# Setup's tables taken in turn behind their own matmuls, a shorter chain of small instructions, and one eviction ahead of the tall high parts

## The diff under test

Four edits. (1) In the chain of small instructions some waits between independent instructions are dropped, and each step of the sine's polynomial becomes one fused instruction. (2) The products of setup signal one by one; for each, ScalarE makes two scaled copies out of psum and VectorE turns that product's table, instead of all three tables at once. ScalarE instead of VectorE makes the high parts of Grow. (3) TensorE does the matmuls for the statistics of set 0 between and behind the products and those of set 1 in turn 0 of the loop; other work of VectorE (statistics of channels 4 to 7, set 1, mixw) comes after the tables. (4) In ScalarE's loop `rows_out(k, 1)`, the second eviction of a chunk, stands ahead of `tall_hi`.

```diff
-            link(V.tensor_scalar(acc, z, fact[6], fact[5], ALU.mult, ALU.add))
-            for f in fact[4::-1]:
-                link(V.tensor_tensor(acc, acc, z, ALU.mult))
-                link(V.tensor_scalar(acc, acc, f, None, ALU.add))
-            link(V.tensor_tensor(acc, acc, z, ALU.mult))
+            link(V.tensor_scalar(acc, z, fact[6], None, ALU.mult))
+            for f in fact[5::-1]:
+                link(V.scalar_tensor_tensor(acc, acc, f, z, ALU.add, ALU.mult))
...
# ScalarE
-            root_of_variance1(0)
+            act.wait_ge(S["setup_v"], 3)
+            for j in range(3):
+                act.wait_ge(S["setup_mm"], j + 1)
+                A.activation(part_tmp[:, 4 * j, :], psum[:, j, 0:256], ACT.Copy, scale=sc[:, 12 + j // 2:13 + j // 2])
+                A.activation(part_tmp[:, 4 * j + 1, :], psum[:, j, 0:256], ACT.Copy, scale=sc[:, 14 + j // 2:15 + j // 2])\
+                    .then_inc(S["setup_t"], 1)
+                if j == 1:
+                    root_of_variance1(0)
+            def rows_table_hi(j):
+                act.wait_ge(S["sum_ready"], j + 1)
+                A.activation(Grow[:, 0, j], g_rows[j], ACT.Copy, scale=ROW_SCALE / G_SCALE).then_inc(S["grow_hi"], 1)
+            rows_table_hi(0)
...
                 if n == 0:
+                    rows_table_hi(1)
                     full_table_hi()
...
+                if chunk_at(n, -2) is not None:
+                    rows_out(chunk_at(n, -2), 1)
                 if tall_at(n, 1) is not None:
                     tall_hi(tall_at(n, 1))
-                if chunk_at(n, -2) is not None:
-                    rows_out(chunk_at(n, -2), 1)
...
# VectorE (turned: the six instructions of one table; summed: its two last)
+            turned(0)
+            mean1(0)
+            turned(1)
+            summed(0)
+            link(summed(1))
+            var1(0)
+            V.tensor_tensor(g_sum, parts[:, 0, :], parts[:, 1, :], ALU.add).then_inc(S["sum_ready"], 1)
+            scale1(0)
+            turned(2)
+            summed(2).then_inc(S["sum_ready"], 1)
+            rows_table_lo(0)
+            rows_table_lo(1).then_inc(S["g_ready"], 1)
+            for m in range(4, 8):
+                channel_stats(m)
...
+            spread1(1)
...
# TensorE
-            for s in range(2):
-                sum1(s, 0)
-                sum1(s, 1)
+            pe.wait_ge(S["g_ready"], 1)
+            for j, r, tables in ((0, 0, (0,)), (1, 0, (1,)), (2, 1, (0, 1))):
...
+                ins.then_inc(S["setup_mm"], 1)
+                if j:
+                    sum1(0, j - 1)
             pe.wait_ge(S["g_ready"], 2)
...
+                if n == 0:
+                    sum1(1, 0)
+                    sum1(1, 1)
```

More of the change, by code:

```diff
@@ L125, in frft_conv_kernel @@
         wmax = sb("wmax", [P, 3])
-        names = """consts_in dft_in mats_in w_in setup_p setup_v setup_a setup_mm g_ready parts_done gcol_hi gcol_lo gcol_ready gfull_hi gfull_lo gfull_ready sum_ready mid_ready mid_in link
+        names = """consts_in dft_in mats_in w_in setup_p setup_v setup_a setup_mm g_ready gcol_hi gcol_lo gcol_ready gfull_hi gfull_lo gfull_ready sum_ready setup_t grow_hi mid_ready mid_in link
             st1_bn st1_v st1_p st1_read st1_a link1 norm_done fold_first fold_done raw_hi raw_lo
@@ L230, in frft_conv_kernel, with table_work @@
         g_rows = [full.rearrange("p (i n) -> p i n", i=2) for full in (g_sum, parts[:, 2, :])]
+        def table_work(j):
+            return [part_tmp[:, 4 * j + n, :] for n in range(4)] + [parts[:, j, 0:256], parts[:, j, 256:512]]
         def minus_im(j):
@@ L491, in _ @@
             A.activation(grid[:, 1, :], grid[:, 1, :], ACT.Sin).then_inc(S["setup_a"], 1)
-            root_of_variance1(0)
+            act.wait_ge(S["setup_v"], 3)
[10 more added lines that the diff above has]
+            rows_table_hi(0)
             def full_table_hi():
-                act.wait_ge(S["sum_ready"], 1)
                 for k, rows in enumerate(g_rows):
@@ L720, in _ @@
             link(V.tensor_scalar(sc[:, 2:3], a, PI, None, ALU.mult))
-            link(V.tensor_scalar(y[:, 0:1], sc[:, 2:3], 0.5, None, ALU.mult))
+            V.tensor_scalar(y[:, 0:1], sc[:, 2:3], 0.5, None, ALU.mult)
             link(V.tensor_scalar(y[:, 1:2], sc[:, 2:3], 0.25, None, ALU.mult))
+            V.tensor_scalar(sc[:, 3:4], y[:, 0:1], -1.0, PI, ALU.mult, ALU.add)
             link(V.tensor_scalar(y[:, 2:3], y[:, 1:2], -1.0, HALF_PI, ALU.mult, ALU.add))
+            V.tensor_scalar(sc[:, 3:4], sc[:, 3:4], PI_LOW, None, ALU.add)
             link(V.tensor_scalar(y[:, 2:3], y[:, 2:3], HALF_PI_LOW, None, ALU.add))
-            link(V.tensor_scalar(sc[:, 3:4], y[:, 0:1], -1.0, PI, ALU.mult, ALU.add))
-            link(V.tensor_scalar(sc[:, 3:4], sc[:, 3:4], PI_LOW, None, ALU.add))
             link(V.tensor_tensor(y[:, 0:1], y[:, 0:1], sc[:, 3:4], ALU.min))
@@ L729, in _ @@
             fact = [-1 / 6, 1 / 120, -1 / 5040, 1 / 362880, -1 / 39916800, 1 / 6227020800, -1 / 1307674368000]
-            link(V.tensor_scalar(acc, z, fact[6], fact[5], ALU.mult, ALU.add))
-            for f in fact[4::-1]:
-                link(V.tensor_tensor(acc, acc, z, ALU.mult))
-                link(V.tensor_scalar(acc, acc, f, None, ALU.add))
-            link(V.tensor_tensor(acc, acc, z, ALU.mult))
+            link(V.tensor_scalar(acc, z, fact[6], None, ALU.mult))
+            for f in fact[5::-1]:
+                link(V.scalar_tensor_tensor(acc, acc, f, z, ALU.add, ALU.mult))
             link(V.tensor_tensor(acc, acc, y, ALU.mult))
+            th, kk = grid[:, 0, :], grid[:, 1, :]
+            V.tensor_scalar(th, th, PI, None, ALU.mult)
             link(V.tensor_tensor(acc, acc, y, ALU.add))
+            V.tensor_scalar(sc[:, 6:7], acc[:, 0:1], float(W), None, ALU.mult)
+            V.tensor_scalar(sc[:, 8:9], acc[:, 0:1], 1e-12, None, ALU.add)
             link(V.reciprocal(sc[:, 4:5], acc[:, 2:3]))
+            V.reciprocal(sc[:, 7:8], sc[:, 6:7])
+            V.reciprocal(sc[:, 9:10], sc[:, 8:9])
             link(V.tensor_tensor(sc[:, 5:6], acc[:, 1:2], sc[:, 4:5], ALU.mult))
[L739 to L746, removed]
+            V.tensor_scalar(th[:, 0:2], th[:, 0:2], sc[:, 5:6], 1.0 / W, ALU.mult, ALU.mult)
+            V.tensor_scalar(th[:, 4:260], th[:, 4:260], sc[:, 5:6], 1.0 / W, ALU.mult, ALU.mult)
             link(V.tensor_scalar(th[:, 2:4], th[:, 2:4], sc[:, 7:8], None, ALU.mult))
@@ L770, in _, with turned, summed, rows_table_lo @@
             spread1(0)
-            dve.wait_ge(S["setup_v"], 3)
+            rc, rs = cos_[:, 4:260], sin_[:, 4:260]
+            rows = g_rows
+            def turned(j):
+                t0, t1, ur, ui, gr, gi = table_work(j)
+                dve.wait_ge(S["setup_t"], j + 1)
+                V.scalar_tensor_tensor(ur, psum[:, j, 256:512], sc[:, 14 + j // 2:15 + j // 2], t0, ALU.mult, ALU.add)
+                link(V.scalar_tensor_tensor(ui, psum[:, j, 256:512], sc[:, 12 + j // 2:13 + j // 2], t1, ALU.mult, ALU.subtract))
+                V.tensor_tensor(gr, ur, rc, ALU.mult)
+                V.tensor_tensor(t1, ui, rs, ALU.mult)
+                V.tensor_tensor(gi, ui, rc, ALU.mult)
+                link(V.tensor_tensor(t0, ur, rs, ALU.mult))
+            def summed(j):
+                t0, t1, ur, ui, gr, gi = table_work(j)
+                V.tensor_tensor(gr, gr, t1, ALU.add)
+                return V.tensor_tensor(gi, gi, t0, ALU.subtract)
+            def rows_table_lo(j):
+                dve.wait_ge(S["grow_hi"], j + 1)
+                return V.scalar_tensor_tensor(Grow[:, 1, j], rows[j], ROW_SCALE / G_SCALE, Grow[:, 0, j], ALU.mult, ALU.subtract)
+            turned(0)
[12 more added lines that the diff above has]
+                channel_stats(m)
+            dve.wait_ge(S["link1"], LINKS1)
+            spread1(1)
             dve.wait_ge(S["mats_in"], 48)
@@ L774, in _ @@
             link(V.tensor_scalar(mixw[:, 1, :], mixw[:, 1, :], -2.0 / float(np.pi), None, ALU.mult))
[L775 to L815, removed]
             def middle_tables():
@@ L986, in _ @@
                     pad_tall(tall_at(n, 2))
-                if (set_at(n, -5) or 0) > 1:
+                if set_at(n, -5):
                     mean1(set_at(n, -5))
-                if set_at(n, -4):
+                if n == 1:
+                    var1(1)
+                if (set_at(n, -4) or 0) > 1:
                     var1(set_at(n, -4))
@@ L1040, in _ @@
             T = nc.tensor
[L1042 to L1048, removed]
             mixed = [0]
@@ L1169, in tall_part @@
                     ins.then_inc(S["tall_mm"], 1)
-            for s in range(2):
-                sum1(s, 0)
-                sum1(s, 1)
+            pe.wait_ge(S["g_ready"], 1)
+            for j, r, tables in ((0, 0, (0,)), (1, 0, (1,)), (2, 1, (0, 1))):
+                terms = [(t, k) for t in tables for k in range(2)]
+                for t, k in terms:
```

(5 more changed lines are left out.)

## The computation

```python
def _frft_1d(x, a):
    a = jnp.clip(a, EPS_A, 2.0 - EPS_A)
    ...
    c1 = jnp.exp(-1j * PI * n ** 2 * tan_a2 / N)
    c2 = jnp.exp(-1j * PI * n ** 2 / (N * sin_a))
    y = jnp.fft.ifft(jnp.fft.fft(x * c1, axis=-1) * c2, axis=-1)
    y = y * c1 / jnp.sqrt(jnp.abs(sin_a) + 1e-12)
    return jnp.fft.fftshift(y, axes=-1)
...
x = x + _L0_conv_ref(_gn(x), L0_conv_alpha, L0_conv_w)   # |Y|, angle(Y)/pi, mixed by w
x = x + _L1_conv_ref(_gn(x), L1_conv_weight)             # 5x5 convolution, reflect padding
```

## The kernel as it stood

| what | before |
|---|---|
| median of 3 runs | 1790.62 us (1789.93 to 1791.49) |
| the profiled execution: its time, its span | 1789.91 us, 1787.9 us |
| busy share: PE, DVE, ACT, POOL | 94%, 74%, 71%, 73% |
| chain that ended last: PE, DVE, ACT, issue | 68%, 14%, 10%, 6% |
| first matmul of the main loop starts | 47.14 us |
| first tall matmul starts | 1653.99 us |

### One profiled run, no edit

How to read it: one execution, slowest core, us unless ns; L and a number is a source line. 1 busy time by engine, 2 the same in 40 slices (tenths; PEclk the granted TensorE clock), 3 DMA queues, 4 the chain that set the end, 5 groups by cost and what they waited for, 6 DMA issues and landing times.

```text
span 1787.9 us, 24686 instructions
## 1 busy us (share of the span) xinstructions
PE 1674.3 (94%) x8209; PEld 847.5 (47%) x8209; DVE 1321.2 (74%) x1805; ACT 1277.2 (71%) x1755; POOL 1299.3 (73%) x1100
## 2 busy tenths in 40 slices
PE   2889999988998899999999999999999999998999
PEld 1334434444553455555555555555554544443444
DVE  7687878789888999777789999778789844443222
ACT  1488888877888899777778999777778972223431
POOL 1477777767777898878777889878777883335873
PEclk8999999999999999999999999999999999999999
DMA  4122223278764246777743346777632359973431
GB/s 135 43 78 100 89 89 106 84 271 290 268 222 137 94 141 231 247 250 261 273 135 124 124 137 243 257 262 255 232 111 85 117 186 336 353 256 113 140 128 65
DMA packets 224669, 315.85 MB, mean 177 GB/s; under 512 B 17648, under 2 KB 158496, under 8 KB 224544
## 3 DMA queue, kind: packets, MB, share of 16 engines
q1 hardware_dynamic: 224544, 314.28, 51.8%
HBM read 179.11 MB, written 134.74 MB: 176 GB/s over the span
## 4 chain that ended last, share of the span: by engine, by line
PE 68%; DVE 14%; ACT 10%; issue 6%; POOL 2%; DMA 0%; ACTq 0%; SPq 0%; POOLq 0%; DVEq 0%
PE psum L1143 22%; PE psum L1099 12%; PE psum L1088 12%; PE psum L1122 11%; PE psum L1167 7%; ACT L574 3%; ACT Z L549 2%; DVE trf L839 2%; DVE pol L862 2%; PE psum L1110 2%; DVE bst L674 1%; ACT pol L574 1%; DVE Z L833 1%; ACT sq L563 1%; ACT trf L575 1%
## 5 line engine op out<-in xcount | busy, mean ns | idle before, releaser
L1143 PE MATMUL psum<-conv_in,convw 128*128 128x512 f16 x2205 | 497.6, 381 | 11.2 <-DVE Gfull L885 7.2
L1099 PE MATMUL psum<-Grow,split 128*128 128x512 f16 x1536 | 365.5, 389 | 44.0 <-DVE Z L833 36.8
L1143 PEld LDWEIGHTS psum<-conv_in,convw 128*128 128x128 f16 x2205 | 213.1, 97 | 288.5 <-issue 38.4
L449 POOL TENSOR_TENSOR sq<-sq,pol 128x512 f32<-128x512 f32 x128 | 171.2, 1338 | 146.2 <-ACT sq L570 146.2
L1099 PEld LDWEIGHTS psum<-Grow,split 128*128 128x128 f16 x1536 | 150.6, 101 | 237.4 <-issue 71.8
L1122 PE MATMUL psum<-Gcol,Z 128*128 128x254 f16 (+1 forms) x2064 | 259.4, 273 | 0.2 <-issue 0.2
L1088 PE MATMUL psum<-arena,mixw 128*128 128x512 f32 x512 | 240.3, 597 | 12.0 <-issue 11.1
L833 DVE TENSOR_TENSOR Z<-psum,Z 128x1024 f16<-128x1024 f32 x128 | 156.1, 1220 | 124.7 <-ACT Z L549 124.6
L1110 PE MATMUL psum<-Gfull,Z 128*128 128x512 f16 x1008 | 225.8, 381 | 6.7 <-DVE trf L839 5.7
L1122 PEld LDWEIGHTS psum<-Gcol,Z 128*128 128x128 f16 x2064 | 201.4, 98 | 59.8 <-issue 28.0
L412 POOL TENSOR_TENSOR conv_in<-x1t,conv_in 128x520 f16<-128x520 f32 x147 | 198.7, 1380 | 30.1 <-ACT conv_in L587 30.1
(11 more groups left out here) (184 smaller groups left out, 2728.5 us busy)
## 6 DMA issues: line engine op xcount, KB each, us to landing
pol_dram<-pol SPq DMA_DIRECT2D x128, 512.0 KB, 2.9
arena<-pol_dram SPq DMA_DIRECT2D x128, 512.0 KB, 5.4
raw<-x SPq DMA_DIRECT2D x64, 512.0 KB, 4.1
arena<-x SPq DMA_DIRECT2D x128, 256.0 KB, 5.3
x_dram<-arena SPq DMA_DIRECT2D x256, 128.0 KB, 2.7
x1t<-x_dram SPq DMA_DIRECT2D x49, 640.0 KB, 4.9
out<-Gfull SPq DMA_DIRECT2D x196, 128.0 KB, 2.3
raw<-x_dram SPq DMA_DIRECT2D x10, 896.0 KB, 5.1
```

Source lines behind the costliest of these rows:

```text
L449: G.tensor_tensor(sq[:, m % 2, 0], sq[:, m % 2, 1], pol[:, m % 4, :, 0, :], ALU.add).then_inc(S["d_done"], 1)
L1099: ins = T.matmul(psum[:, f, :], split[:, k, xt, f, c, kb, :], Grow[:, gt, kb].rearrange("p i r -> p (i r)"), start=(kb, xt, gt) == terms[0 ...
L1143: ins = T.matmul(psum[:, 5 + n, :], convw[:, b % 2, wt, (0, 2, 1)[n], kx, :], conv_in[:, k % 2, xt, blocks, 4 - kx:4 - kx + W], start=(kx, ...
```

## Forecast, written ahead of the run

The prediction took the loop as tied to TensorE between two stretches that hold it up, so gains there reach the end: 1790.6 - 10.5 (setup) - 8.9 (passage) = 1771 us, range 1766 to 1778.

## Measured

Run time went down by 1.1%.

The changed kernel took 1771.33 us (median of 4 runs, 1770.51 to 1771.57) against 1791.05 us (1789.93 to 1792.5) for the kernel before on the same chip: ratio 0.9889, 95% interval 0.9871 to 0.9906, so about 19.7 us less (by the interval, 16.8 to 23.1 us). The two profiled spans, 1787.9 and 1769.8 us, differ by 18.1 us. In the page the busy shares hardly move (PE 94% in both, DVE 74% to 75%, ACT 71% to 72%): the change removed waiting in two short stretches and almost no work.

What follows compares the result with a forecast made beforehand.

Steps and rivals of the forecast that it cites:

- 10.5 us from setup: Setup: the first main matmul, at 47.14 us before, was put near 36.5 us, 10.5 us gained.
- 8.9 us from the eviction: Passage to the tall groups: chunk 48's matmuls end near 1645.1 instead of 1653.99 us, 8.9 us gained.
- The 36.5 us that it names for the first main matmul: End of setup: forecast start of the main loop's first matmul, which waits for VectorE's low part of Grow.
- The chain of small instructions gains about 2 us: Setup: about twelve steps of 0.17 us vanish or hide, so the products start some 2 us before 18.01 us.
- Turning tables 0 and 1 behind their own products is the large part of setup: Setup: tables 0 and 1, twelve instructions of about 0.42 us, run largely under TensorE with products in turn.
- Behind the products only table 2, its sums, scale and low parts are left: Setup after the products: only these remain; ScalarE takes copies and high parts, and some statistics leave the path.
- Four us for GpSimd's work on top of table 2: Setup: GpSimd's normalisation falls on table 2 and stretches VectorE's instructions (1.38 us for 0.42); 4 us allowed against the gain.
- What setup gains reaches the end: Whole loop: it is tied to TensorE between the two stretches, so setup's 10.5 us was expected to reach the end.
- Chunk 48's 45 matmuls follow one another, 8.9 us gained: Passage: the other 30 matmuls follow the first 15 at once, ending near 1645.1 instead of 1653.99 us.
- The forecast's 6.5 us for the 30: Passage: chunk 48's last 30 matmuls, 9.55 us before, take about 6.5 us at the pace of the first 15.
- The tall groups do not run dry: Tall part: the next tall group's load, behind chunk 47's stores, comes earlier too, so tall rows should not run dry.
- The way to a slower kernel that the forecast named: GpSimd stretches table 2, ScalarE's copies hold VectorE, setup gains nothing, tall groups starve: 1795 us; slower given 0.02.

## Looking back

### Why the prediction held

The main cause: two waits of TensorE were shortened, and between them the kernel is tied to TensorE, so both gains reach the end and add.

At the start TensorE waits for VectorE's last low part of Grow. VectorE began the tables at 20.27 in place of 27.23 us and took 15.60 in place of 19.86 us from there to that low part, so the first main matmul came at 35.91 in place of 47.14 us. At the passage the last 30 matmuls of chunk 48 no longer wait for an eviction that ScalarE did behind a copy which itself waited for GpSimd; chunk 48 with its wait took 9.91 in place of 18.82 us.

With setup's edits alone the first tall matmul came 10.88 us earlier, with the eviction's edit alone 7.26 us, with both 18.13 us; the medians fell by 12.5, 9.1 and 19.7 us. The single medians add to 21.6 us, which their intervals (9.7 to 15.0 and 5.7 to 12.2 us) allow.

Forecast were 1771 us in all, 10.5 us from setup and 8.9 us from the eviction; measured were 1771.33 us. (The 36.5 us that it names for the first main matmul are 10.6 us before 47.14, taken as 10.5.) That the time agrees within 0.3 us is in part luck: by the traces the first tall matmul came 18.13 us earlier and not 19.4, and two terms inside setup's forecast missed in opposite directions, as told below.

- *The chain of small instructions gains about 2 us.* It gained 2.49 us: the products start at 15.52 in place of 18.01 us. Six fused steps of the polynomial take 1.16 us together. With this edit alone only 1.54 us of it reached the first main matmul, as the sixteen products took 10.11 us in that run and 9.19 us in the kernel before.
- *Turning tables 0 and 1 behind their own products is the large part of setup.* Held: with the wait for the last product put back, and all else as changed, the first main matmul started 5.24 us later (41.15 us) and the kernel took 1777.79 us. Of setup's 11.23 us that leaves 11.23 - 2.49 - 5.24 = 3.5 us for ScalarE's copies and high parts and for the statistics that now come behind the tables. It fits what the traces show: VectorE's work from the first table instruction to the last low part fell by 19.86 - 15.60 = 4.26 us, and ScalarE's two copies now stand ahead of it for 0.87 us (19.40 to 20.27), which leaves 3.4 us. How much each of these edits gave was not tried.
- *Behind the products only table 2, its sums, scale and low parts are left.* Missed: the last product ended at 24.82 us, and table 2 began at 28.56. In these 3.7 us VectorE finished table 1, made the sums of tables 0 and 1 and their addition, and did the statistics of set 0. It was busy almost without a pause from 23.18 us to its last low part, so setup is VectorE's work in a row, and what counts is when it begins and how much it is.
- *Four us for GpSimd's work on top of table 2.* Too large; this term of the sum was mis-sized. Three two-input instructions of table 2 took 0.75, 1.38 and 1.26 us in place of 0.42, and on the chain of waits the last low part of Grow took 1.36 us beside GpSimd, about twice the 0.68 us of each low part in the kernel before, which ran clear of it. The excess is 0.33 + 0.96 + 0.84 + 0.68 = 2.8 us. The forecast also sets it against the gain as if the change brought it, but the kernel before paid as much already: its 1.38 us (the row that the forecast cites), 1.37, 1.41 and 1.01 us would by the same operations clear of GpSimd have been 0.42, 0.41, 0.68 and 0.16 us, 3.5 us in all. So the collision was no new cost. The Trainium skill, GPSIMD Engine Reference, section Specifications, names VectorE instructions with two SBUF inputs among those that contend with GpSimd; the trace agrees, as beside the same normalisation (28.75 to 29.95 us) an instruction with two SBUF inputs took 0.75 us in place of 0.42, and one with an input in psum 0.47 us, as without it. VectorE is not always the one that loses: a two-input instruction at 33.40 us took 0.41 us while GpSimd's next normalisation, begun at 33.19 us, took 2.13 us in place of 1.20.
- *What setup gains reaches the end.* Held, with a small loss. The first main matmul gained 11.23 us, the first column matmul 9.90 us (47.74 against 57.64), chunk 47's matmuls 9.19 us (1610.18 against 1619.37). Of these 1.3 us, 1.1 us lie in the first 24 row matmuls, which took 4.74 + 4.44 us after and 5.30 + 2.75 us before, at different granted clocks (the last section), and 0.2 us in VectorE's low part between them, which now starts behind a statistics instruction. Another 0.7 us was lost in the loop up to chunk 47.
- *Chunk 48's 45 matmuls follow one another, 8.9 us gained.* They took 9.91 us in place of 18.82: 8.91 us. It is two things: a wait of 5.85 us (1638.59 to 1644.44), and 30 matmuls that took 9.55 us behind it where 30 x 129.91 / 600 = 6.50 us is the pace of the tall matmuls, 3.05 us. The forecast's 6.5 us for the 30 is near the 6.61 us that they have in the kernel after (9.91 x 30 / 45), but not twice the 3.42 us of the 15 that it names, which is 6.84 us and would give 8.6 us.
- *The tall groups do not run dry.* Held: the 600 tall matmuls took 129.91 us before, after and with each part of the change by itself. The next load of tall rows did come earlier (issued at 1631.17 in place of 1645.70 us), but as the kernel before had no wait there either, that was not needed.

The way to a slower kernel that the forecast named, GpSimd stretching most of table 2, was small, 2.8 us beside 11.23 us gained, and as old as the kernel before.

### What to carry to other kernels

In a kernel that is tied to one engine, look for the few stretches where that engine waits, and read in the chain which instruction releases it: microseconds saved there came through 1,590 us of loop nearly whole, though they are 1% of the span. An eviction that another engine waits for should not stand in program order behind work that waits for something slow itself; here one such place cost 8.9 us. When several products feed the same work, signal each of them: one late common signal cost 5.2 us. A stretched instruction in the trace of the kernel before is a cost that is already paid; a forecast counts it against a change only as far as the change adds to it.

### What the runs showed of the hardware

The long wait of TensorE cost more than its length here. Stretches of the kernel before and after (columns: length, busy time of PE, PEld, DVE, ACT and POOL with counts, granted clock of TensorE, DMA share, GB/s), first the pause of the kernel before and the 30 matmuls behind it:

```profile
1638.60:1644.40 5.80, 0.00 (x0) 0.00 (x0) 0.75 (x1) 2.60 (x2) 3.67 (x4) 0.92 0.04 13
1644.40:1654.00 9.60, 9.56 (x31) 3.74 (x32) 0.25 (x2) 2.51 (x2) 3.50 (x4) 0.69 0.70 220
```

and chunk 48 in the kernel after, with its shorter wait of 0.88 us in front:

```profile
1625.90:1635.90 10.00, 9.95 (x46) 4.45 (x47) 2.10 (x6) 2.50 (x2) 7.01 (x6) 1.00 0.51 162
```

In finer stretches of the kernel before the granted clock is 1.00 up to 1643.0 us, has a mean of 0.68 from there to 1644.4, is 0.50 from 1644.4 to 1650.0 and again 1.00 from 1651.0. So it fell near the end of the pause, and the matmuls behind it ran first at the lower of the two levels (1.2 GHz) and then at 2.4 GHz. That is the 3.05 us beside the wait of 5.85 us. With only 0.88 us of wait in front, the clock stays at 1.00. With setup's edits alone, where the eviction was late as before, the 30 matmuls took 9.62 us at a mean of 0.69 again.

At the start the pace of the matmuls makes a run's trace uncertain by about a microsecond. The first row and column matmuls, in the kernel before

```profile
47.10:57.60 10.50, 8.01 (x25) 2.95 (x26) 3.06 (x5) 2.78 (x5) 3.42 (x3) 0.72 0.00 0
```

in the kernel after

```profile
35.90:47.70 11.80, 9.61 (x29) 3.92 (x30) 6.54 (x17) 2.88 (x5) 3.24 (x3) 0.68 0.03 11
```

and in the kernel before with the eviction moved alone, whose setup is the same as before:

```profile
47.90:59.20 11.30, 8.80 (x25) 3.13 (x26) 3.07 (x5) 2.78 (x5) 3.42 (x3) 0.70 0.00 0
```

The mean clock is 0.72, 0.68 and 0.70. From the first row matmul to the first column matmul it took 10.50 us in the kernel before, 11.18 with the shorter chain alone and 11.22 with the eviction moved alone; with the tables in their new order it took 10.89 us (eviction put back), 11.83 (the whole change) and 12.25 (all tables behind the last product). Two traces with the very same setup thus differ by 0.72 us (before, and the eviction moved alone) and by 0.94 us (the whole change, and the same with the eviction put back). So a large part of the 1.3 us that the start lost need not come from the change, and whether more of it than the 0.2 us in VectorE's low part is the change's own doing stays open. The first twelve row matmuls took 5.30 us in the kernel before, all at 0.50, and 4.40 us at a mean of 0.62 with the eviction moved alone. The sixteen products of setup took between 9.19 and 10.18 us with the setup of before; the profile shows no lower clock there (1.00 from 18.0 to 27.0 us), though in the kernel before the first of their weight loads started 0.86 us apart and the later ones 0.43. The Trainium skill, TensorE: Matmul & The Clock Gate, Part 1, says that the number of slow matmuls at a start differs from run to run of one kernel; these traces, of two kernels with the same setup, agree: 5.30 against 4.40 us for the same twelve. Differences under about 1.5 us between two single traces of such a start should not be read as effects of an edit.
